# Normalised rows of the recurrent slots computed on ScalarE instead of VectorE

**Profile.** One profiled execution on the slowest core, in us unless ns is written; L12 is line 12 of the kernel. 1 busy time (PEld: TensorE's weight loads), 2 busy tenths in 40 slices (PEclk: granted clock), 3 DMA queues, 4 the chain that ended last, 5 costly groups with the idle time before them and its releaser, 6 DMA issues.

```text
span 1535.0 us, 25098 instructions
## 1 busy us (share of the span) xinstructions
PE 1332.5 (87%) x9968; PEld 945.0 (62%) x9968; DVE 1063.6 (69%) x2882; ACT 789.7 (51%) x1179; POOL 222.1 (14%) x228
## 2 busy tenths in 40 slices
PE   0899987899889998889979999788997999878995
PEld 0667765656557666666647667565655677656663
DVE  4777864478787776358877778447778778644676
ACT  3555653455455655355636645535555546534662
POOL 3001000042121010004321010003412010000003
PEclk9999999999989998899989999999998999979998
DMA  4000000000000000000000000000000000000000
GB/s 175 0 1 1 1 8 22 2 1 1 7 21 1 1 0 28 2 2 1 1 7 22 1 1 8 21 2 1 1 8 21 1 1 1 8 8 2 1 1 15
DMA packets 13681, 15.67 MB, mean 10 GB/s; under 512 B 2158, under 2 KB 10748, under 8 KB 13436
## 3 DMA queue, kind: packets, MB, share of 16 engines
q1 hardware_dynamic: 12508, 8.82, 1.9%
q10 hardware_dynamic: 1056, 5.24, 0.9%
HBM read 11.97 MB, written 2.10 MB: 9 GB/s over the span
## 4 chain that ended last, share of the span: by engine, by line
PE 47%; DVE 34%; ACT 11%; POOL 3%; issue 3%; DVEq 0%; POOLq 0%
PE ps L488 15%; PE ps L483 10%; DVE stats L1003 4%; ACT kf L913 4%; PE ps L493 4%; DVE xn L1023 4%; PE ps L494 4%; DVE sa L1105 2%; DVE sbb L1094 2%; PE ps L607 2%; ACT L834 2%; POOL rstd L432 2%; PE ps L478 2%; PE ps L596 2%; PE ps L611 2%
## 5 line engine op out<-in xcount | busy, mean ns | idle before, releaser
L432 POOL TENSOR_TENSOR rstd<-veps,HALF 128x4 f32<-128x4 f32 x96 | 105.2, 1096 | 1227.5 <-DVE veps L1015 1066.0
L499 PE MATMUL ps<-CONST 128*128 128x128 f32 x1552 | 191.9, 281 | 0.0
L499 PEld LDWEIGHTS ps<-CONST 128*128 128x128 f32 x1552 | 187.0, 198 | 1.7 <-issue 1.5
L797 ACT ACTIVATE hp<-ps,VECS 128x512 f32<-128x512 f32 x64 | 49.7, 777 | 262.7 <-PE ps L478 262.7
L488 PE MATMUL ps<-mr,WE 128*128 128x512 f32 x256 | 132.9, 601 | 2.7 <-ACT mr L937 2.7
L1055 DVE TENSOR_REDUCE smax<-ps 128x16 f32<-128x2048 f32 x32 | 73.3, 2291 | 86.1 <-PE ps L573 86.1
L483 PE MATMUL ps<-W,kf 128*128 128x128 f32 x1024 | 125.2, 275 | 0.0
L488 PE MATMUL ps<-mk,W 128*128 128x512 f32 x256 | 120.6, 616 | 4.6 <-DVE mk L1038 4.6
L483 PEld LDWEIGHTS ps<-W,kf 128*128 128x128 f32 x1024 | 119.5, 192 | 3.0 <-issue 3.0
L1276 DVE SCALAR_TENSOR_TENSOR x<-ps,gt,x 128x128 f32<-128x128 f32 x352 | 98.9, 343 | 16.1 <-PE ps L483 15.9
L493 PE MATMUL ps<-hp,W 128*128 128x512 f32 x192 | 106.4, 637 | 0.9 <-ACT hp L797 0.9
(11 more groups left out here) (172 smaller groups left out, 2622.6 us busy)
## 6 DMA issues: line engine op xcount, KB each, us to landing
W<-wl ACTq DMA_DIRECT2D x4, 832.0 KB, 5.5
x<-xs SPq DMA_DIRECT2D x8, 256.0 KB, 3.3
ctxs<-ctxT SPq DMA_DIRECT2D x8, 256.0 KB, 3.1
kf<-bias_rows SPq DMA_DIRECT2D x8, 256.0 KB, 2.6
out<-xn SPq DMA_DIRECT2D x8, 256.0 KB, 2.3
WE<-we ACTq DMA_DIRECT2D x1, 1536.0 KB, 9.1
ROWB<-rows SPq DMA_DIRECT2D x1, 268.0 KB, 5.4
kf<-wx ACTq DMA_DIRECT2D x1, 192.0 KB, 7.7
```

The source lines that it names most:

```text
L432: nc.gpsimd.tensor_tensor(rstd[s][:, :], veps[s][:, :], HALF[:, :], ALU.pow).then_inc(sig["rstd"][s], 1)
L499: nc.tensor.matmul(ps[s][:, bank, 0:P], IDENT, IDENT, start=True, stop=True)
```

**Timings so far.**

- median of 3 runs (lowest to highest): 1535.5 us (1534.83 to 1537.5)
- the profiled execution: 1536.8 us, span in the trace 1535.0 us
- mean granted TensorE clock: 0.961
- busy, share of the span: PE: 1332.5 us, 87%
- DVE: 1063.6 us, 69%
- ACT: 789.7 us, 51%
- POOL: 222.1 us, 14%
- chain that ended last, by engine: PE 47%, DVE 34%, ACT 11%, POOL 3%, issue 3%
- `xn` rows by VectorE (line 1023), all uses: 78.1 us busy, 288 instructions
- `rstd` roots by GpSimd (line 432): 105.2 us busy, 96 instructions

**Task.**

```python
for l in range(4):
    h = layernorm(x, ln1_w[l], ln1_b[l])       # (x - mean) * rsqrt(var + eps) * w + b
    xk, xv, xr = mixes of h and time_shift(h)
    k, v, sr = xk @ Wk[l].T, xv @ Wv[l].T, sigmoid(xr @ Wr[l].T)
    x = x + (sr * wkv(time_decay[l], time_first[l], k, v)) @ Wo[l].T
    h = layernorm(x, ln2_w[l], ln2_b[l])
    xk, xr = mixes of h and time_shift(h)
    x = x + sigmoid(xr @ Wcr[l].T) * (square(relu(xk @ Wck[l].T)) @ Wcv[l].T)
...
```

**Patch.** In the slots, ScalarE writes `xn` as `rstd * x + less`, where `less = -mean * rstd`. VectorE writes `-mean` into `less` in `variances`, ahead of the instruction that signals the variance; GpSimd multiplies it by `rstd` in an instruction behind the root, after waiting for it. ScalarE takes the channel mix's rows first and the time mix's behind them, both ahead of `normed_h`. The rows that begin the attention and the experts (`xa`) stay on VectorE, under a signal of their own.

```diff
             # variances, VectorE
+            done(s, nc.vector.tensor_scalar(less[s][:, :], mvar[s][:, :, 0], -1.0, None, ALU.mult))
             nc.vector.tensor_scalar(veps[s][:, :], mvar[s][:, :, 1], eps, None, ALU.add).then_inc(
                 sig["var"][s], 1)
...
             # root, GpSimd
+            if (seen[s] - 1) % ADDED["rstd"] < 2 * LAYERS - 1:
+                pool.wait_ge(sig["rstd"][s], past("rstd", p) + seen[s])
+                nc.gpsimd.tensor_tensor(less[s][:, :], less[s][:, :], rstd[s][:, :], ALU.mult).then_inc(
+                    sig["less"][s], 1)
...
             # ScalarE
+            def normed_rows(p, s, n):
+                act.wait_ge(sig["less"][s], past("less", p) + n)
+                if p and n == 1:
+                    act.wait_ge(sig["stored"][s], past("stored", p))
+                for b in range(ROWS):
+                    last = nc.scalar.activation(xn[s][:, b, :], x[s][:, b, :], ACT.Identity,
+                                                bias=less[s][:, b:b + 1], scale=rstd[s][:, b:b + 1])
+                last.then_inc(sig["xn"][s], 1)
...
             for time_mix, channel_mix in slots(p):
+                if channel_mix:
+                    c, m = channel_mix
+                    normed_rows(p, c, 2 * m + 1)
                 if time_mix:
                     s, l = time_mix
+                    if l:
+                        normed_rows(p, s, 2 * l)
                     normed_h(p, s, l, 1)
...
             # slots, VectorE
                 if l:
-                    normed(s, xn, x).then_inc(sig["xn"][s], 1)
+                    norms[s] += 1
...
-                if p and m == 0:
-                    dve.wait_ge(sig["stored"][c], past("stored", p))
-                normed(c, xn, x).then_inc(sig["xn"][c], 1)
+                norms[c] += 1
```

More of the change, by code:

```diff
@@ L70 @@
     "z_part", "z_added", "z_done",
-    "next_var", "next_rstd", "x1_ready", "ahead_xn", "rows_out", "first_xn",
+    "xa_ready", "less", "next_var", "next_rstd", "x1_ready", "ahead_xn", "rows_out", "first_xn",
 ]
@@ L76 @@
     {name: 16 for name in ("x_loaded", "ctx_loaded", "stored")}, bias_loaded=32,
-    **{name: 2 * LAYERS + 2 + ROUNDS for name in ("var", "rstd")}, xn=2 * LAYERS + 1, rows_out=1,
+    **{name: 2 * LAYERS + 2 + ROUNDS for name in ("var", "rstd")}, less=2 * LAYERS - 1, xn=2 * LAYERS - 1, xa_ready=2, rows_out=1,
     **{name: 2 * LAYERS + 1 + ROUNDS for name in ("xT", "h")},
@@ L160, in network @@
         msq = per_stream("msq", [P, ROWS])
+        less = per_stream("less", [P, ROWS])
         ctxs = per_stream("ctxs", [P, N])
@@ L547, in turned @@
                     def turned(s):
-                        pe.wait_ge(sig["xn"][s], past("xn", p) + 2 * LAYERS)
+                        pe.wait_ge(sig["xa_ready"][s], past("xa_ready", p) + 1)
                         transposes(s, xn, 0).then_inc(sig["xT"][s], 1)
@@ L697, in turned_tokens @@
                         if j == 0:
-                            pe.wait_ge(sig["xn"][s], past("xn", p) + 2 * LAYERS + 1)
+                            pe.wait_ge(sig["xa_ready"][s], past("xa_ready", p) + 2)
                         else:
@@ L862, in _ @@
                     for time_mix, channel_mix in slots(p):
+                        if channel_mix:
+                            c, m = channel_mix
+                            normed_rows(p, c, 2 * m + 1)
                         if time_mix:
                             s, l = time_mix
+                            if l:
+                                normed_rows(p, s, 2 * l)
                             normed_h(p, s, l, 1)
                         if channel_mix:
-                            c, m = channel_mix
                             normed_h(p, c, m, 2)
@@ L1162, in _ @@
                             if not time_mix:
-                                normed(0, xa, x).then_inc(sig["xn"][0], 1)
+                                normed(0, xa, x).then_inc(sig["xa_ready"][0], 1)
                         if channel_mix:
@@ L1190, in _ @@
                     maxima(0, 0)
-                    normed(1, xa, x).then_inc(sig["xn"][1], 1)
+                    normed(1, xa, x).then_inc(sig["xa_ready"][1], 1)
                     maxima_to_blocks(0, 0)
```

**Outcome.** Change in run time: +1.4%.

| | before | after |
|---|---|---|
| median | 1536.2 us (1534.83 to 1537.5, 4 runs) | 1556.75 us (1556.27 to 1557.89, 4 runs) |
| the profiled execution, its span | 1536.8, 1535.0 us | 1557.89, 1554.7 us |
| mean granted TensorE clock | 0.961 | 0.966 |

The change made the kernel slower: ratio 1.0138, 95% interval 1.0123 to 1.0153.

What follows compares the result with a forecast made beforehand. The prediction took latency to bound slots 2 to 7: 24 x 0.8 = 19 us lost, 3 us back elsewhere, 1535.5 + 19 - 3 = 1551.5 us. It predicted 1551 us, range 1540 to 1567 us, slower with chance 0.83.

Steps and rivals of the forecast that it cites:

- a chain of waits: Slots 2 to 7: latency, not a busy engine, sets the end; the change adds 0.8 us a slot, 19 us over 24.
- ScalarE's rows: Time mix in slots 2 to 7: four rows need 1.1 to 1.55 us and a handover, about 0.3 us more.
- GpSimd's product: Behind the root in slots 2 to 7: 0.3 us, plus 0.1 us for its wait.
- The negation: On VectorE ahead of the variance's signal in slots 2 to 7: about 0.08 us added, an estimate.
- the freed half of VectorE's rows: Slots 2 to 7: the second half of VectorE's 2.14 us of rows, once freed, gains almost nothing.
- The closing slots: Four slots losing a VectorE row group, up to 1.07 us each; 3 us back together with later passes' first slots.
- The first slots of the three later passes: They lose a VectorE row group ahead of other work, up to 1.07 us each; 3 us back together with closing slots.
- The feared drop of TensorE's clock: A longer TensorE gap could lower its granted clock, stretching the range upward; no size given.

**Why the prediction was right, and which terms were off.**

The forecast was 1551 us, slower, because the rows of the recurrent slots stand on a chain of waits; it came to 1556.75 us (ratio 1.0138, interval 1.0123 to 1.0153). Mechanism and direction were right. That the number lies so near is in part luck, as 5.1 us of TensorE's clock, for which the forecast had no term, fell on the good side (below); without them it would have been about 1562 us, an estimate.

The main cause is latency in the 24 slots that hold a time mix of layer 1 or later: the normalised rows that the time mix waits for are done later. Each slot took 22.92 us before and 23.85 us after, 22.8 us in all (forecast: 0.8 us a slot, 19 us in all), and TensorE's idle time in front of the transposes went from 0.70 to 1.63 us. With ScalarE writing only the channel mix's rows, the slot took 22.98 us; with ScalarE writing only the time mix's rows, 23.82 us. So nearly the whole cost is in the time mix's rows, which follow the last root, and ScalarE's 90 us of added work as such cost nothing there.

Each part of the slot's 0.94 us was measured.

- ScalarE's rows, forecast 0.3 us more than VectorE's: 0.53 us. VectorE's first row to the transposes took 1.17 us, ScalarE's 1.70 us. With rows on ScalarE but no negation and no product, so that the mean is left in, the slot grew by 0.53 us. The forecast priced a row at 277 to 386 ns by instructions with no operand or one taken from a column of SBUF; these rows take two, scale and bias, and each took 478 ns.

The Trainium skill's page "ScalarE: Activation LUTs", section "What ACT_TABLE_LOAD costs", puts an activation at 186 ns, 0.833 ns for each element, 93 ns for each such operand, with 93 ns of overlap between neighbours; by it, as an estimate, a row is 479 ns and four are 1.64 us. The trace agrees: 478 ns and 1.65 us.

- GpSimd's product, forecast 0.4 us with its wait: 0.27 us. The product itself took 0.20 us, between the 0.18 us of a small fill and the 1.01 us of the power, near the low end. The 0.18 us was itself a mean of 0.26 and 0.10 us: the first of the two fills, in the set-up, began while VectorE's rows ran, the other did not.
- The negation, forecast 0.08 us once: 0.14 us. VectorE negates twice in a slot, and both stand in its order ahead of the last variance, about 0.07 us each; with the negation for the channel mix's rows alone the slot grew by 0.06 us. With product and negations in place but rows on VectorE, the slot grew by 0.40 us, which is 0.27 and 0.14 within rounding.
- That the freed half of VectorE's rows would gain nothing in a slot: held. VectorE's wait for ScalarE's `hp` grew from 40.7 us to 130.4 us over the kernel: it reaches the same wait earlier, and `hp` comes later.

Outside these slots the forecast counted 3 us back, for the closing slot of each pass (it holds only the last channel mix) and the first slot with a channel mix in each later pass, since VectorE would have fewer rows in front of other work. The profiled executions show 7.1 us back in the closing slots with the attention and experts behind them, and 2.8 us lost in the first slots, so the net of 4.3 us comes near, but not for that reason.

- The closing slots: the early rows let the channel products start 0.3 us sooner, 1.2 us in all. Of the rest, 5.1 us is TensorE's clock: in three of four closing slots of before these eight products took 5.40 us, partly at 1.2 GHz, and after the change 3.70 us in all four. What turned the clock is not shown, and the shorter gap in after is not it. With only the channel mix's rows on ScalarE the gap in front of the products was as short (0.73 us) and three of four took 5.40 us; with only the time mix's rows there it was 1.13 us and all four took 3.70. The last 0.8 us was not traced.
- The first slots of the three later passes, counted as a gain, cost 0.39 to 0.66 us each. The chain there does not go through the slot's rows: VectorE had written them while waiting for another root, and what followed was its norm for the previous pass's output and then GpSimd's output rows, for which VectorE waits 0.54 us before and 0.53 us after. The first slot of the first pass cost 1.09 us.

The set-up, which the change doesn't touch, was 1.2 us longer in the profiled execution.

The feared drop of TensorE's clock through longer gaps did not come with this change: its mean went from 0.961 to 0.966, though the gap in front of the transposes grew from 0.70 to 1.63 us. A drop did come in four slots, 1.69 us each, of the kernel without negation and product, where that gap is 1.22 us. So longer gaps alone did not bring it.

**What to carry to other kernels.**

In a stage bound by latency, price a moved piece of work by its time on the chain (handover, issue to last result), not by the load that it takes off an engine: 55 us taken off VectorE were worth nothing in the slots, and 0.94 us more of chain cost 24 times itself. Ask of each half separately whether anybody waits for it: the channel mix's half of this change was off the path and cost 0.06 us in a slot, the time mix's half alone cost 0.90 us. An algebraic rewrite that needs one more small operation (here, minus mean times root) can put that operation and its handover on the chain: here it stood behind the root and cost 0.27 us. And compare stretches, not only totals: the clock in the closing slots and an unchanged set-up moved the totals of these kernels by up to 5 us.

**What the runs showed of the hardware.**

TensorE's clock fell or held behind gaps that look alike: in the kernel before, the closing slots of the first and of the third pass have the same gaps (1.14 us before the products), yet the granted clock is 0.79 in one stretch and 1.00 in the other, and the products took 5.40 and 3.70 us. With a gap of 0.73 us there, all four took 3.70 us after the change, and three of four 5.40 us with only the channel mix's rows on ScalarE. The length of the gaps alone did not tell which way the clock went.

In the set-up, four rows on VectorE, a group that takes 1.12 us in the kernel before, took 6.01 us in two of the profiled kernels. The timeline of before, and then of the kernel with only the channel's rows on ScalarE:
```profile
20.21 1.12 DVE L255 TENSOR_SCALAR kf<-x,next_mvar,next_rstd 128x128 f32<-128x128 f32 x4 [11.10 <-POOL next_rstd L287]
21.11 0.26 POOL L374 MEMSET hp<- 128x4 f32 x1
...
21.36 0.69 DVE L259 TENSOR_TENSOR kf<-kf,ROWB 128x512 f32<-128x512 f32 x1
21.43 2.23 POOL L377 MEMSET vz<- 128x2560 f32 x1
...
23.91 2.23 POOL L377 MEMSET vz<- 128x2560 f32 x1
24.13 2.13 DVE L248 TENSOR_SCALAR next_veps<-next_mvar 128x4 f32<-128x4 f32 x1
```
```profile
20.22 6.01 DVE L256 TENSOR_SCALAR kf<-x,next_mvar,next_rstd 128x128 f32<-128x128 f32 x4 [11.12 <-POOL next_rstd L288]
21.12 0.11 POOL L375 MEMSET hp<- 128x4 f32 x1
...
21.33 2.24 POOL L378 MEMSET vz<- 128x2560 f32 x1
...
23.80 2.24 POOL L378 MEMSET vz<- 128x2560 f32 x1
```
In both, GpSimd's first small fill begins 0.90 us after the rows. In before it takes 0.26 us and ends just after the rows (21.37 and 21.33 us); its like takes 0.10 us later on. In the other kernel it takes 0.11 us, and the rows end at 26.23 us, only when both of GpSimd's large fills are over (26.04 us). So one side was held up each time, by turns. The second large fill of before did the same to VectorE's small `next_veps`, a 128x4 form that takes 0.17 us elsewhere: 2.13 us, until 26.26, with the fill over at 26.14. VectorE's TENSOR_TENSOR beside the first large fill (L259) took 0.69 us. That the fills hold VectorE up is read from the order of events in these traces; it was not tested, and what decided the turn is not seen. The start of the first slot moved by 3.9 us with it (50.41 to 54.32 us), with no change in that work.

The Trainium skill's page "SBUF — State Buffer", section "Who interferes with whom", says that a VectorE instruction of this kind, where it uses both of its ports, shares one pair with GpSimd, and that whichever issues first blocks the other for its whole length. The traces agree that the one held waits for the other's end, 26.23 and 26.26 us behind fills that ended at 26.04 and 26.14; which of the two had issued first, the starts in them do not tell.
